# The fourth low halves of the two inner layers made by GpSimd instead of VectorE

### What is the reference?

```python
def attn(x):                          # Wq, bq, Wk, bk, Wv: 128 wide
    q, k, v = x @ Wq.T + bq, x @ Wk.T + bk, x @ Wv.T
    D = where(i >= j, 0.96875 ** (i - j), 0)
    return ((q @ k.T) * D) @ v

def ffn(x):                           # weights are -1, 0 or 1; s_* scale each output
    h = silu((x @ w1.T) * s1) * ((x @ w2.T) * s2)
    h = gelu((h @ h1.T) * sh1)        # inner layer 1, 512 x 512
    h = gelu((h @ h2.T) * sh2)        # inner layer 2, 512 x 512
    return (h @ w3.T) * s3

x = x + layernorm(attn(layernorm(x)))
x = x + layernorm(ffn(layernorm(x)))
```

### What does the change do?

The calls for block 3 in both layers leave VectorE's order and enter GpSimd's, behind block 2. In the last tile's layer 2 the fourth low half stays on VectorE, as before. The two semaphores that VectorE raised for block 3 go away, and `low_done` counts four low halves a tile on GpSimd's.

```diff
         def low_done(layer, tile, m):
-            by_pool, by_dve = (hb_lo_done, hb_lo_last) if layer == 1 else (hc_lo_done, hc_lo_last)
-            return (by_dve, count(tile)) if m == K - 1 else (by_pool, count(tile, K - 1, m + 1))
+            return hb_lo_done if layer == 1 else hc_lo_done, count(tile, K, m + 1)
...
 # GpSimd
             def body(tile):
...
                 gelu_low(tile, 1, 1)
                 gelu_low(tile, 2, 1)
                 inverse_root(behind, 3)
+                gelu_low(tile, 3, 1)
                 residual2(behind)
                 gelu_low(tile, 0, 2)
                 gelu_low(tile, 1, 2)
                 inverse_root(ahead2, 1)
                 gelu_low(tile, 2, 2)
+                gelu_low(tile, 3, 2)
...
             def last_body(tile):
                 gelu_low(tile, 0, 1)
                 gelu_low(tile, 1, 1)
                 gelu_low(tile, 2, 1)
+                gelu_low(tile, 3, 1)
...
 # VectorE
-            def gelu_low(tile, m, layer):
-                hi, lo, hi_done, lo_done = ((hb_hi, hb_lo, hb_hi_done, hb_lo_last) if layer == 1
-                                            else (hc_hi, hc_lo, hc_hi_done, hc_lo_last))
-                wait(dve, hi_done, count(tile, K, m + 1))
-                lo_part(lo[:, m, :], h_g[m][:], hi[:, m, :], lo_done)
...
             def body(tile):
                 ahead2, ahead1, behind = after(after(tile)), after(tile), before(tile)
                 ahead3 = None if is_number(tile, TILES - 3) else after(ahead2)
                 x1_stats(ahead1)
-                gelu_low(behind, K - 1, 2)
...
                 ffn_bias(behind)
-                gelu_low(tile, K - 1, 1)
                 silu_gate(ahead1, 0)
```

More of the change, by code:

```diff
@@ L158, in sandwich @@
         h2_ps, gelu2_done, hc_hi_done, hc_lo_done = sem("h2_ps"), sem("gelu2_done"), sem("hc_hi_done"), sem("hc_lo_done")
-        hb_lo_last, hc_lo_last = sem("hb_lo_last"), sem("hc_lo_last")
         w3_ps, ffnT_done, ffn_ps, ffn_n_done, result_done = sem("w3_ps"), sem("ffnT_done"), sem("ffn_ps"), sem("ffn_n_done"), sem("result_done")
@@ L790, in last_body @@
                 behind = before(tile)
-                gelu_low(behind, K - 1, 2)
-                gelu_low(tile, K - 1, 1)
                 ffn_stats(behind)
-                dve.wait_ge(hc_lo_done, count(tile, K - 1, K - 2))
+                dve.wait_ge(hc_lo_done, count(tile, K, K - 2))
                 dve.wait_ge(hc_hi_done, count(tile, K, K - 1))
@@ L799, in last_body @@
                     dve.wait_ge(hc_hi_done, count(tile, K) + h)
-                    lo_part(hc_lo[:, K - 1, half(h)], h_g[K - 1][:, half(h)], hc_hi[:, K - 1, half(h)], hc_lo_last)
+                    lo_part(hc_lo[:, K - 1, half(h)], h_g[K - 1][:, half(h)], hc_hi[:, K - 1, half(h)], hc_lo_done)
                 dve.wait_ge(ln_rstd[3], count(behind))
@@ L1102, in last_body @@
                         pe.wait_ge(hc_hi_done, count(tile, K) + h)
-                        pe.wait_ge(hc_lo_last, count(tile) + h)
+                        pe.wait_ge(hc_lo_done, count(tile, K) + h)
                         part(LAST_W[h][:, half(h)], W_3 + k * P, hc_hi[:, k, half(h)], False, False)
```

### Where does the old version spend its time?

How to read it: one execution, slowest core, us unless ns; L and a number is a source line. 1 busy time by engine, 2 the same in 40 slices (tenths; PEclk the granted TensorE clock), 3 DMA queues, 4 the chain that set the end, 5 groups by cost and what they waited for, 6 DMA issues and landing times.

```text
span 471.8 us, 7937 instructions
## 1 busy us (share of the span) xinstructions
PE 448.1 (95%) x2306; PEld 365.9 (78%) x2306; DVE 359.9 (76%) x1085; ACT 330.2 (70%) x591; POOL 220.9 (47%) x191
## 2 busy tenths in 40 slices
PE   6789899999999999999999999999999999999893
PEld 5576768878787887878788787878788787877683
DVE  5766887868888786888868688797868777787625
ACT  3546577777777777786776777777777777867753
POOL 1526244562635446363544646264454625444343
PEclk9979999999999999999999999999999999999998
DMA  8010000101010010101002010100201010000102
GB/s 291 36 45 24 1 24 0 46 24 47 22 47 22 0 49 18 44 22 44 22 0 66 0 44 22 44 22 0 67 0 44 24 45 1 15 31 1 45 1 67
DMA packets 20247, 16.16 MB, mean 34 GB/s; under 512 B 1024, under 2 KB 17664, under 8 KB 19968
## 3 DMA queue, kind: packets, MB, share of 16 engines
q1 hardware_dynamic: 19936, 15.67, 10.1%
q10 hardware_dynamic: 288, 0.21, 0.3%
HBM read 7.48 MB, written 4.19 MB: 25 GB/s over the span
## 4 chain that ended last, share of the span: by engine, by line
PE 46%; DVE 30%; issue 13%; ACT 6%; POOL 2%; DMA 1%; DVEq 1%; ACTq 0%; POOLq 0%; SPq 0%
PE ps_h L961 24%; PE ps_z L961 9%; DVE stats L595 6%; DVE gate L678 5%; DVE h_a L684 4%; ACT ha_hi L441 4%; DVE ha_lo L610 4%; DVE x L654 3%; DVE mean_var L602 3%; PE ps_att L918 3%; PE ps_z L892 3%; PE ps_z L903 2%; PE ps_att L910 2%; DVE hc_lo L610 2%; PE ps_att L892 2%
## 5 line engine op out<-in xcount | busy, mean ns | idle before, releaser
L453 ACT ACTIVATE h_g<-ps_h,scales 128x512 f32<-128x512 f32 x127 | 87.2, 687 | 64.0 <-PE ps_h L961 63.6
L961 PE MATMUL ps_h<-hb_hi,w_hi 128*128 128x512 f32 (+1 forms) x256 | 101.9, 398 | 1.7 <-ACT hc_hi L455 1.7
L961 PE MATMUL ps_h<-ha_lo,w_hi 128*128 128x512 f32 x256 | 102.1, 399 | 1.2 <-DVE ha_lo L610 0.8
L961 PE MATMUL ps_h<-ha_hi,w_hi 128*128 128x512 f32 x256 | 101.8, 398 | 0.0
L961 PE MATMUL ps_h<-hb_lo,w_hi 128*128 128x512 f32 (+1 forms) x256 | 99.4, 389 | 0.0
L297 POOL TENSOR_TENSOR rstd<-var_eps,neg_half 128x4 f32<-128x4 f32 x63 | 69.0, 1094 | 63.7 <-DVE var_eps L607 60.6
L303 POOL TENSOR_TENSOR hc_lo<-h_g,hc_hi 128x512 fp32r<-128x512 f32 x47 | 60.7, 1291 | 78.2 <-ACT hc_hi L455 78.2
L610 DVE TENSOR_TENSOR ha_lo<-h_a,ha_hi 128x512 fp32r<-128x512 f32 x61 | 60.6, 993 | 18.3 <-ACT ha_hi L441 18.3
L303 POOL TENSOR_TENSOR hb_lo<-h_g,hb_hi 128x512 fp32r<-128x512 f32 x48 | 61.8, 1288 | 20.4 <-ACT hb_hi L455 20.4
L961 PEld LDWEIGHTS ps_h<-ha_lo,w_hi 128*128 128x128 f32 x256 | 48.1, 188 | 16.4 <-DVE ha_lo L610 6.3
L441 ACT ACTIVATE ha_hi<-h_a 128x512 fp32r<-128x512 f32 x64 | 40.7, 636 | 27.9 <-DVE h_a L684 27.9
(11 more groups left out here) (124 smaller groups left out, 766.9 us busy)
## 6 DMA issues: line engine op xcount, KB each, us to landing
x_in<-in_x SPq DMA_DIRECT2D x16, 256.0 KB, 2.8
x_late<-x SPq DMA_DIRECT2D x16, 256.0 KB, 2.4
out<-result SPq DMA_DIRECT2D x15, 256.0 KB, 2.6
w_raw<-in_ffn_w SPq DMA_DIRECT2D x2, 1024.0 KB, 9.4
w_raw<-in_ffn_w SPq DMA_DIRECT2D x1, 512.0 KB, 6.4
w_raw<-in_ffn_w SPq DMA_DIRECT2D x1, 256.0 KB, 10.5
out<-result SPq DMA_DIRECT2D x2, 128.0 KB, 1.8
table<-in_table ACTq DMA_DIRECT2D x1, 193.5 KB, 3.3
```

Source lines behind the costliest of these rows:

```text
L453: nc.scalar.activation(h_g[m][:], ps_h[m % 2][:], ACT.Gelu, scale=s_m).then_inc(done, 1)
L961: return nc.tensor.matmul(out, w, half if exact else half.bitcast(F32), start=start, stop=stop)
```

### How long did it take before?

| | |
|---|---|
| time, median of three runs | 472.88 us |
| time of the profiled execution | 473.64 us |
| its span in the profile | 471.8 us |
| granted TensorE clock, mean | 0.99 |
| TensorE (PE) busy | 448.1 us (95%) |
| VectorE (DVE) busy | 359.9 us (76%) |
| ScalarE (ACT) busy | 330.2 us (70%) |
| GpSimd (POOL) busy | 220.9 us (47%) |

### Did it help?

Faster: a run takes 1.3% less time than it did.

The change makes the kernel faster: 467.21 us (467.03 to 467.30) against 473.1 us on the same chip (four runs of each), a ratio of 0.9874 with a 95% interval from 0.9857 to 0.9891. The profiled execution took 467.23 us; its span fell from 471.8 to 465.4 us. These 6.4 us are more than the 5.9 between the medians, since the profiled execution before (473.64 us) was a little longer than its median.

The account below looks back on a forecast made before the run. The prediction took TensorE to bound the kernel. Removing its stop in 14 tiles of 0.38 us gave 5.3 us, cut to 5.0 for possibly longer waits on ha_lo, hence 467.9 us, range 465.5 to 471.5.

Parts of the forecast that it names:

- The stop and its size: TensorE before the last layer's last hc_lo product (block 3): two steps take 0.84 us, not 0.46; 0.38 us lost per tile.
- the 8.0 us of the list of waits: Listed wait, in 14 tiles, of the last low half's load for VectorE's hc_lo of block 3; said to overstate the loss.
- When the low half is ready: GpSimd, behind the high half, takes 1.30 us and is done near 259.2, some 0.8 us before TensorE asks at 260.03.
- VectorE's relief: VectorE sheds 32 operations of 0.68 us, less the last tile's; counted as nothing.
- the gates mostly wait for tanh: VectorE's gates: reason given for counting nothing for the operations it sheds.
- Layer 1's half: Layer 1's fourth low half: read with slack on either engine, so counted as nothing.
- The feared turn: VectorE's last ha_lo behind GpSimd's new operation: TensorE held 1.7 us in 14 tiles, about 491 us; slower outcome given 0.07.
- The sum of 5.3 us: TensorE's stop before the last hc_lo product removed: 14 x 0.38 = 5.3 us less.
- a longer wait on ha_lo: TensorE's other late operand, ha_lo of block 3: some gain may turn into longer waits, so 5.0 us is taken.

### Why was the prediction right?

It said 467.9 us, in a range from 465.5 to 471.5, and 467.21 us was measured. **The main cause of the outcome is that the low half of layer 2's fourth block is now ready before TensorE asks for it, so that a stop of about 0.4 us in each of 14 tiles is gone.** What shows it: with both low halves left on VectorE and only this one operation put ahead of the statistics of x1 in VectorE's order, the kernel took 467.32 us, the same as with the change (467.21).

Point by point:

- *The stop and its size.* The prediction took 0.38 us a tile, by the starts of three products in one tile, and not the 8.0 us of the list of waits. Over all 14 tiles of the trace before, the steps into and out of that product took 5.76 us more than 0.23 us each, 0.41 a tile; after the change they take none. The wait of the weight load overstates the loss, since the product in front of it is still running.
- *When the low half is ready.* Expected near 1.3 us behind the fourth high half and some 0.8 us before it is needed; in the trace after, it ends 0.73 us before its product starts (256.40 and 257.13).
- *VectorE's relief was counted as nothing.* This holds. With spare work of the same size in the old places, VectorE was as busy as before and a tile took 26.76 us, as without it. The reason given, that the gates mostly wait for tanh, doesn't hold: in the trace before, VectorE stood idle for tanh before 12 of its 64 gates.
- *Layer 1's half was counted as nothing.* It does two things that nearly cancel. Moved alone, it made a tile 0.08 us shorter (27.18 against 27.27), about 1 us in all, and the kernel still measured 473.31 us against 473.1, no difference; layer 2's alone measured 467.55. The gain comes with ScalarE's first activation of layer 2, which in the ten tiles of the loop starts 0.10 us after its product where layer 1's half is on VectorE and 0.02 where it is on GpSimd, with the spare work on VectorE too; why is argued (fewer register operations for the wait conditions) and not shown by a run of its own. The loss is in the first tile: two GpSimd operations on end hold VectorE's normalisations of x2 to 3.02 us instead of 2.06, and TensorE stands a microsecond longer.
- *The feared turn.* The strongest way to the other side was that GpSimd's new operation would hold up VectorE's last ha_lo, 1.7 us a tile. It didn't: in the tile at 255 us, ha_lo was over 0.03 us after GpSimd's operation had begun, and TensorE's wait for ha_lo fell from 6.3 to 5.6 us over the span. The two engines do hold each other up, but wherever the two met ha_lo was first, as the prediction expected of the one tile it had looked at.

The sum of 5.3 us, cut to 5.0 for a longer wait on ha_lo, was a little small against the 5.9 measured. The stops took 5.8 us, 0.41 a tile and not the 0.38 of the one tile that was read; one stop of 0.69 us, in the tile at 394 us, raises the mean. The wait on ha_lo became shorter and not longer, which is 0.8 us of the steady part (0.97 in all, 0.16 of it also with layer 2's half alone), and the first tile took about as much back. That these two, both outside the sum, nearly cancel was luck; the mechanism and its size were not.

### What carries over to other kernels?

Where an engine runs a fixed order and is idle a quarter of the time, ask which of its operations stands behind others that nobody waits for yet: putting that one first gave here all that moving it to another engine gave. Read a gain from the starts of the bottleneck's instructions and not from the wait of its loads; where two kernels start the same products in the same order, the steps compared one by one say where each tenth of a microsecond goes, and here they showed a second effect on an engine that the change hadn't touched. When work is added to GpSimd, look at which VectorE operation it will meet, in the first tile too, where the order is another.

### What did the hardware show unexpectedly?

- GpSimd and VectorE hold each other up by whole operations, depending on VectorE's operation. A subtraction of two SBUF tiles on VectorE took 0.68 us alone. Where it started while a GpSimd subtraction or addition was still running, it ended 0.54 to 0.56 us after that one, in 43 of 44 cases in the trace before and in 43 of 44 after, and so took up to 1.62 us by how early it had started. The reverse: where VectorE's hc_lo had begun 0.17 us earlier, GpSimd's power of the variances took 1.38 us instead of 1.01 (14 times before, none after). The four normalisations of x2 (one SBUF tile each) took 1.10 us alone, 2.06 beside one GpSimd operation and 3.02 beside two, 0.96 more for each. The statistics of x1 beside a GpSimd subtraction kept their 0.27 us each. The Trainium skill, SBUF — State Buffer, section "Who interferes with whom", says that the two share a pair of ports as an exclusive lock, taken by VectorE operations with two SBUF inputs or in a two-port mode, and that "Issue order, not op shape, decides who blocks." The durations of this case agree.
- TensorE's granted clock differed, near 25 us, between executions of the same work. Up to that point all six kernels run the same instructions, and yet the profiles show 0.50 for 6.8 us in the kernel before (25.3 to 32.1) and with layer 2's half alone, and for 3.4 us in the kernel after (24.6 to 28.0) and with hc_lo put earlier. So differences of some tenths of a microsecond between two profiles up to the first last layer can be the clock's.
- After TensorE had stood for 1.6 us in the first tile, the granted clock was 0.50 from 51.8 to 55.0 us in the profile with the spare work, and 0.50 from 51.1 to 54.5 us with layer 1's half moved alone; after the same stop in the changed kernel's profile it stayed at 1.00.
